# Self-attention start, the passage to cross-attention and the router's start, reordered

**Profile.** One profiled execution on the slowest core, in us unless ns is written; L12 is line 12 of the kernel. 1 busy time (PEld: TensorE's weight loads), 2 busy tenths in 40 slices (PEclk: granted clock), 3 DMA queues, 4 the chain that ended last, 5 costly groups with the idle time before them and its releaser, 6 DMA issues.

```text
span 423.7 us, 17749 instructions
## 1 busy us (share of the span) xinstructions
PE 400.9 (95%) x8039; PEld 313.3 (74%) x8039; DVE 199.5 (47%) x494; ACT 257.1 (61%) x310; POOL 48.8 (12%) x62
## 2 busy tenths in 40 slices
PE   8798799999999999999999999999989999999992
PEld 5574476686686686686686686686868899999991
DVE  2588656446446446446446446445674421111114
ACT  5446656766766766766766766766676326444450
POOL 4402000000000000000000000204020024222003
PEclk9999999999999999999999999999999999999997
DMA  7700202211211211211211211013000021111001
GB/s 205 214 5 2 74 5 76 76 27 53 76 20 61 76 21 59 76 26 54 76 25 54 76 28 52 3 43 114 2 0 2 2 99 51 52 50 51 0 2 50
DMA packets 7102, 21.53 MB, mean 51 GB/s; under 512 B 1145, under 2 KB 3458, under 8 KB 7026
## 3 DMA queue, kind: packets, MB, share of 16 engines
q1 hardware_dynamic: 7026, 20.37, 15.0%
HBM read 19.91 MB, written 0.46 MB: 48 GB/s over the span
## 4 chain that ended last, share of the span: by engine, by line
PE 79%; issue 8%; DVE 5%; ACT 5%; POOL 1%; DMA 1%; POOLq 0%; ACTq 0%; DVEq 0%
PE ps L1177 20%; PE ps L1193 17%; PE ps L1032 10%; PE ps L1023 10%; PE ps L1959 8%; PE ps L1935 6%; PE ps L900 2%; ACT probs L1368 2%; ACT hid L2026 1%; PE ps L713 1%; DMA contexts_or_experts<-in_experts 1%; PE ps L678 1%; DVE inv L840 1%; PE ps L1207 1%; ACT L2026 1%
## 5 line engine op out<-in xcount | busy, mean ns | idle before, releaser
L1368 ACT ACTIVATE probs<-ps,shift 125x896 f32<-125x896 f32 x192 | 179.4, 1005 | 79.8 <-PE ps L1177 79.1
L1177 PE MATMUL ps<-q_own,k_t 32*125 32x224 f32 x1536 | 93.0, 369 | 1.7 <-ACT probs L1368 1.7
L1177 PEld LDWEIGHTS ps<-q_own,k_t 32*125 32x125 f32 x1536 | 65.0, 181 | 38.6 <-ACT probs L1368 28.4
L1193 PEld LDWEIGHTS ps<-probs,values 125*32 125x32 f32 x3072 | 75.2, 110 | 19.0 <-issue 13.4
L1193 PE MATMUL ps<-probs,values 125*32 125x168 f32 (+1 forms) x3072 | 85.9, 260 | 0.2 <-ACT probs L1368 0.2
L2026 ACT ACTIVATE hid<-ps,b 128x512 f32<-128x512 f32 (+1 forms) x72 | 42.8, 636 | 46.6 <-PE ps L1935 46.5
L1959 PE MATMUL ps<-contexts_or_experts,hid 128*128 128x128 f32 x504 | 59.1, 275 | 1.0 <-DVE acc L2124 0.6
L1959 PEld LDWEIGHTS ps<-contexts_or_experts,hid 128*128 128x128 f32 x504 | 58.4, 192 | 1.9 <-ACT hid L2026 1.5
L1042 DVE COPY values<-ps 125x512 f32<-125x512 f32 x46 | 31.8, 692 | 45.8 <-PE ps L1032 45.2
L1032 PE MATMUL ps<-wts,contexts_or_experts 128*32 128x128 f32 (+1 forms) x1536 | 51.2, 274 | 0.8 <-DVE shift L1401 0.8
L1023 PE MATMUL ps<-contexts_or_experts,wts 128*32 128x500 f32 x384 | 49.2, 587 | 1.4 <-DVE q_t L1416 0.7
(11 more groups left out here) (159 smaller groups left out, 239.7 us busy)
## 6 DMA issues: line engine op xcount, KB each, us to landing
contexts_or_experts<-in_ctx_t SPq DMA_DIRECT2D x16, 750.0 KB, 4.4
contexts_or_experts<-in_experts SPq DMA_DIRECT2D x9, 512.0 KB, 3.2
x_and_y_cross<-in_mask SPq DMA_DIRECT2D x1, 656.2 KB, 12.2
const<-in_constants SPq DMA_DIRECT2D x1, 580.0 KB, 12.7
xt<-in_x_t SPq DMA_DIRECT2D x2, 224.0 KB, 2.6
xn<-in_x SPq DMA_DIRECT2D x1, 448.0 KB, 7.1
wts<-in_w_t SPq DMA_DIRECT2D x1, 384.0 KB, 5.1
out<-x_and_y_cross SPq DMA_DIRECT2D x1, 256.0 KB, 2.8
```

The lines of the kernel that those rows point to most:

```text
L1177: last = nc.tensor.matmul(ps[0:KW, bank, at:at + GW], k_t[u][rows_, t * KW:(t + 1) * KW], q_own[u][rows_, :, :].rearrange("p h s -> p (h s ...
L1193: last = nc.tensor.matmul(ps[32 * g:32 * g + 32, OUT_BANK, at:at + w], values[u][0:KW, t, VC * h:VC * h + 32], probs[j % 2][0:KW, bank, fi ...
L1368: nc.scalar.activation(probs[j % 2][0:KW, 2 * pair:2 * pair + 2, :], ps[0:KW, 2 * pair:2 * pair + 2, 0:2 * GW], ACT.Exp, bias=shift[u][0:K ...
```

**Timings so far.**

- median of 3 runs: 425.67 us
- the profiled execution's own time: 425.01 us
- its span in the profile: 423.7 us
- TensorE matmul busy: 400.9 us (95%)
- ScalarE (ACT) busy: 257.1 us (61%)
- VectorE (DVE) busy: 199.5 us (47%)
- GpSimd (POOL) busy: 48.8 us (12%)
- TensorE busy between 52 and 298 us (sequences 1 to 15 of cross-attention, mostly): 244.58 of 246.00 us
- TensorE busy between 8 and 12 us: 2.15 of 4.00 us
- TensorE busy between 36 and 42 us: 3.97 of 6.00 us
- TensorE busy between 308 and 312 us: 2.70 of 4.00 us

**Task.**

```python
x = layernorm(x + self_attention(x))          # scores + slope * distance
x = layernorm(x + cross_attention(x, ctx, mask))   # keys and values from ctx, 16 x 1500 x 128
# feed-forward: 8 experts, the best 2 of each token, and a shared one
routing = softmax(xf @ router_w.T + router_b)
sel_w, sel_idx = top_k(routing, 2)
comb = zeros.at[rows, sel_idx].set(sel_w / sel_w.sum())
out = ffn(xf, shared) + sum(comb[:, e] * ffn(xf, expert_e))
x = layernorm(x + out)
```

**Modification.**

- Self-attention: ScalarE takes the exponential of the slopes first, then the squares of the first half. The second half's queries are evacuated from PSUM by ScalarE, with a bias scaled ahead, and no longer by VectorE, where they stood ahead of the first bound. TensorE multiplies ones by ones five times (128x128, float32, nobody reads them) between the first value projection and the product that spreads the first bound.
- Passage: VectorE takes the largest query of sequence 0 alone (1 of 16 sequences, not 9 at once) before the first bound, the other eight later; the largest key is reduced ahead of it; the shift is computed ahead of `worst`. The second third of the early values goes to bank 6, not 5, and is copied by VectorE, not ScalarE. ScalarE takes the first deviation ahead of the second third of the keys. GpSimd rounds the selectors (`sel`) after its work for all sequences, not in the passage.
- Router: VectorE lowers the logits of the first part (bias, largest, difference) between the reciprocal of the last attention part and the multiplication by it, not after; the code is split into functions for that.

A declaration is left out of the diff.

```diff
@@ -581,7 +582,7 @@
             BOUND_BANK = (6, 5)
             PV_BANK = (6, 5, 6, 5)
             PADS = 7
-            WARM_BANK, WARM_UP = 3, 8
+            WARM_BANK, WARM_UP, KEEP_BUSY = 3, 8, 5
 
             def sync(sp):
                 sp.dma_start(wts[:, WQ1:WV1, :], w_t[:, WQ1:WV1, :]).then_inc(x_in, 16)
@@ -708,9 +709,13 @@
                                     start=(h == 0), stop=(h == 1))
                     last.then_inc(pv_done, 1)
 
+                def keep_busy(n):
+
+                    for _ in range(n):
+                        nc.tensor.matmul(ps[:, WARM_BANK, 0:P], ones[:, :], ones[:, :], start=True, stop=True)
+
                 pe.wait_ge(pads_set, 1)
-                for n in range(WARM_UP):
-                    nc.tensor.matmul(ps[:, WARM_BANK, 0:P], ones[:, :], ones[:, :], start=True, stop=True)
+                keep_busy(WARM_UP)
                 pe.wait_ge(x_in, 48)
                 for a in range(2):
                     if a == 1:
@@ -721,6 +726,7 @@
                 pe.wait_ge(early_in, 16)
                 norms(0)
                 value_projection(0)
+                keep_busy(KEEP_BUSY)
                 spread_terms(0)
                 scores(0)
                 value_projection(1)
@@ -737,6 +743,12 @@
                 products(3)
 
             def scalar(act):
+                def take_q():
+
+                    act.wait_ge(projected, 3)
+                    nc.scalar.activation(q[:, HALF:TOK], ps[:, PROJ[1][0], 0:HALF], ACT.Identity, bias=q_bias[:, 0:1],
+                                         scale=SCALE).then_inc(q_ready, 1)
+
                 def take_k(a):
                     act.wait_ge(projected, 2 * a + 2)
                     for half in range(2):
@@ -748,6 +760,7 @@
                 def square(a):
                     if a == 1:
                         act.wait_ge(norms_done, 2)
+                        act.wait_ge(k_ready, 4)
                     act.wait_ge(q_ready, a + 1)
                     nc.scalar.activation(squares[0], q[:, a * HALF:(a + 1) * HALF], ACT.Square)\
                              .then_inc(squared[a], 1)
@@ -757,14 +770,15 @@
 
                 act.wait_ge(pads_set, 3)
                 nc.scalar.activation(warm[:, :], ones[:, 0:1], ACT.Exp)
-                act.wait_ge(x_in, 48)
-                square(0)
                 act.wait_ge(early_in, 16)
-                act.wait_ge(biases_set, 1)
-                take_k(0)
                 act.wait_ge(rows_in, 16)
                 nc.scalar.activation(factor[:, :], row[:, ROW_SL:ROW_SL + H], ACT.Exp, scale=c("position"))\
                          .then_inc(factor_ready, 1)
+                act.wait_ge(x_in, 48)
+                square(0)
+                act.wait_ge(biases_set, 2)
+                take_k(0)
+                take_q()
                 take_k(1)
                 square(1)
                 for u in range(UNITS):
@@ -776,9 +790,10 @@
                                          ps[:, 0:GROUPS, 0:2 * US * S], ACT.Exp,
                                          bias=shift[:, u // 2:u // 2 + 1]).then_inc(exp_done, 1)
 
-            def take_q(dve, a):
-                dve.wait_ge(projected, 2 * a + 1)
-                nc.vector.tensor_scalar(q[:, a * HALF:(a + 1) * HALF], ps[:, PROJ[a][0], 0:HALF],
+            def take_q(dve):
+
+                dve.wait_ge(projected, 1)
+                nc.vector.tensor_scalar(q[:, 0:HALF], ps[:, PROJ[0][0], 0:HALF],
                                         bias[:, BQ1:BQ1 + 1], SCALE, ALU.add, ALU.mult).then_inc(q_ready, 1)
 
             def bound_terms(dve, a):
@@ -852,12 +867,13 @@
             def vector(dve):
                 nc.vector.memset(mask_max[:, :], 0.0).then_inc(mask_done, 1)
                 dve.wait_ge(x_in, 48)
-                take_q(dve, 0)
+                nc.vector.tensor_scalar(q_bias[:, :], bias[:, BQ1:BQ1 + 1], SCALE, None, ALU.mult)\
+                         .then_inc(biases_set, 1)
+                take_q(dve)
                 dve.wait_ge(early_in, 16)
                 nc.vector.tensor_scalar(k_bias[:, :], c("of_half"), bias[:, BK1:BK1 + 1], None, ALU.mult)\
                          .then_inc(biases_set, 1)
                 set_factors(dve)
-                take_q(dve, 1)
                 bound_terms(dve, 0)
                 take_bound(dve, 0)
                 take_v(dve, 0)
@@ -904,12 +920,17 @@
 
             def take(self, dve, num_bank, den_bank):
 
+                self.invert(dve, den_bank)
+                self.take_values(dve, num_bank)
+
+            def invert(self, dve, den_bank):
                 dve.wait_ge(self.summed, 1)
-                inv = xt[:, self.cols]
-                nc.vector.reciprocal(inv, ps[:, den_bank, 0:self.n]).then_inc(self.inv_ready, 1)
+                nc.vector.reciprocal(xt[:, self.cols], ps[:, den_bank, 0:self.n]).then_inc(self.inv_ready, 1)
+
+            def take_values(self, dve, num_bank):
                 dve.wait_ge(self.inv_ready, 1)
                 dve.wait_ge(self.summed, 2)
-                nc.vector.tensor_tensor(att[:, self.cols], ps[:, num_bank, 0:self.n], inv, ALU.mult)\
+                nc.vector.tensor_tensor(att[:, self.cols], ps[:, num_bank, 0:self.n], xt[:, self.cols], ALU.mult)\
                          .then_inc(self.num_ready, 1)
                 dve.wait_ge(self.num_ready, 1)
                 nc.vector.tensor_scalar(att[:, self.cols], att[:, self.cols], bias[:, BV2:BV2 + 1], None,
@@ -1096,7 +1117,7 @@
             PRODUCT_BANK = (4, 6)
             TURN_BANK = 4
             K0_BANK = (0, 1, 2)
-            V0_BANK = (3, 5, PROJ_BANK)
+            V0_BANK = (3, OUT_BANK, PROJ_BANK)
 
             def batches(eng, body):
 
@@ -1147,9 +1168,9 @@
                 pool.wait_ge(q_ready, 1)
                 for b in range(2):
                     take(b, b)
-                pool.wait_ge(consts_in, 16)
-                nc.gpsimd.tensor_tensor(sel_flat[:, :], c("sel"), ones[:, 0:1].to_broadcast([P, 8 * P]), ALU.mult)\
-                         .then_inc(sel_ready, 1)
+                def round_sel():
+                    nc.gpsimd.tensor_tensor(sel_flat[:, :], c("sel"), ones[:, 0:1].to_broadcast([P, 8 * P]), ALU.mult)\
+                             .then_inc(sel_ready, 1)
 
                 def body(b, u):
                     if there(b + 2):
@@ -1158,6 +1179,7 @@
                             pool.wait_ge(q_ready, 2)
                         take(b + 2, u)
                 batches(pool, body)
+                round_sel()
                 pool.wait_ge(first.turned, 2)
                 add_output_bias(ROW_BO2).then_inc(residual_ready, 1)
 
@@ -1237,11 +1259,12 @@
                 first.turn(pe, 0, TURN_BANK)
                 pe.wait_ge(k0_ready, 2)
                 project_q(0)
+                pe.wait_ge(first.y_ready, 2)
                 early_v(1)
                 pe.wait_ge(terms_ready, 1)
                 sum_terms()
-                pe.wait_ge(v0_ready, 2)
-                pe.wait_ge(first.y_ready, 2)
+                pe.wait_ge(v0_ready, 1)
+                pe.wait_ge(first_sums.att_ready, UNITS)
                 pe.wait_ge(q_ready, 1)
                 pe.wait_ge(q_own_ready, 1)
                 pe.wait_ge(k0_ready, NKC)
@@ -1344,8 +1367,8 @@
 
                 nc.scalar.activation(first_sums.warm[:, :], ones[:, 0:1], ACT.Sqrt)
                 early_keys(0)
+                first.norm.deviation(act, 0)
                 early_keys(1)
-                first.norm.deviation(act, 0)
                 early_keys(2)
                 early_values(0)
                 first.take_turned(act, 0, TURN_BANK)
@@ -1354,7 +1377,6 @@
                 nc.scalar.activation(q_flat[:, 0:PART0], ps[:, Q_BANK[0], 0:PART0], ACT.Identity,
                                      bias=q_bias[:, 0:1], scale=SCALE).then_inc(q_ready, 1)
                 first.norm.deviation(act, 1)
-                early_values(1)
                 nc.scalar.activation(first_sums.warm[:, :], ones[:, 0:1], ACT.Exp)
 
                 def body(b, u):
@@ -1383,8 +1405,14 @@
 
                 def bound_terms(b):
 
+                    largest_of_thirds(b)
+                    scale_terms(b)
+
+                def largest_of_thirds(b):
                     dve.wait_ge(kmax3_ready, NKC * (b + 1))
                     nc.vector.tensor_reduce(k_max[:, :], k_max3[:, :], AX.X, ALU.max).then_inc(kmax_ready, 1)
+
+                def scale_terms(b):
                     dve.wait_ge(kmax_ready, b + 1)
                     nc.vector.tensor_scalar(terms[:, :], c("head"), k_max[:, 0:1],
                                             q_max[:, bass.ds(b, 1)], ALU.mult, ALU.mult)\
@@ -1397,9 +1425,9 @@
                     nc.vector.tensor_reduce(bound[:, :], ps[:, PROJ_BANK, 0:H], AX.X, ALU.max)\
                              .then_inc(bound_ready, 1)
                     dve.wait_ge(bound_ready, b + 1)
-                    nc.vector.tensor_tensor(worst[:, :], worst[:, :], bound[:, :], ALU.max)
```

(35 more changed lines are left out.)

**Estimate beforehand.** TensorE was taken to bound the kernel, with the win in three gaps where it waits for VectorE and ScalarE chains. 0.6 + 1.1 - 0.2 + 0.8 = 2.3 us off 425.67 gave 423.3 us, range 421.8 to 425.2.

**Effect.** Run time went down by 0.6%.

The kernel after takes 422.58 us (median of 9 runs, 421.73 to 424.37), the kernel before 425.25 us (9 runs, 423.2 to 427.03). The ratio is 0.994 with a 95% interval of 0.9921 to 0.9959: 2.67 us by the medians, 1.7 to 3.4 us by the interval (0.0041 and 0.0079 of 425.25). The ratios in this document come with their intervals from the runs of a series and need not equal the quotient of the two medians.

What follows compares the result with a forecast made beforehand.

Steps and rivals of the forecast that it cites:

- a gain of 2.3: Whole kernel: 0.6 at the start, 1.1 in the passage, 0.2 lost by the late rounding, 0.8 in the router, in us.
- Start: Self-attention's first gap: the spreading product near 11.3 instead of 11.93 us, set by the products of ones; 0.6 us won.
- my 1.1 to 1.4: Start's gap: estimated us for the five products of ones at full clock, against 2.36 at the warm-up's pace.
- the terms near 10.3: Start: VectorE should have the bound's terms near 10.3 us, with second queries' evacuation gone and factors set early.
- I expect the products to bring nothing.: Start's gap: the products of ones bring nothing, as the clock showed no fall there before.
- Passage: Before cross-attention: 1.8 us off VectorE's chain, 1.1 counted, as scores and GpSimd's query spreading then hold the first exponential.
- Late rounding: GpSimd's selector rounding, 1.89 us, moves to a stretch where VectorE has slack: at most 0.2 us lost.
- Router: Logits lowered earlier bring their exponential forward by 1.3 us; the choice of experts starts hardly earlier; about 0.8 us stays.

**Why the prediction was right, and where a step missed.**

The forecast was 423.3 us, from a gain of 2.3 (425.67 less 2.3 is 423.37); 422.58 us and 2.67 were measured, the latter from 425.25.

**Main cause.** Three waits of TensorE for chains of small operations were shortened, and the work behind moved up by as much: about 0.6 to 1.0 us in self-attention, 0.99 us in the passage, 0.71 us in the router. The passage's changes alone gave a ratio of 0.9962 and the same 10.8 us from output projection to first exponential (11.76 before); the router's change alone gave 13.47 us instead of 14.20 from the router's product to the first down-projection. In the passage the cause is shown to be one operation on VectorE, `worst` (the running maximum of the bounds, 128x1), that stood ahead of the shift (the bias of the exponentials) while GpSimd rounded the selectors: with `worst` ahead of the shift again and the rounding back beside it, `worst` took 1.76 us, the stretch was 11.75 us again, and the kernel took 423.68 us (ratio 0.9972). The start's new order was not run by itself; its share is read from traces.

A second part of the gain was in no term of the forecast. The mean granted clock was 0.991 or less in 21 of 39 executions of the kernel before, whose median was 425.49 us against 424.48 in the others, and in 1 of 9 of the kernel after. Between executions above 0.991 alone the gain is 1.95 us (424.48 to 422.53); the rest of the 2.67 goes with the lower clock having become rarer. The executions come from different series, so this split is an estimate.

**Start.** Forecast: the spreading product 0.6 us earlier, and the five products of ones (128x128, written into the gap, read by nobody), not the bound's terms, set its time. Right: counted from the landed inputs it came 0.53 us earlier (6.21 to 5.68), and without the products 0.71 us earlier still (4.97). The products took 1.38 us, at the end of my 1.1 to 1.4. The forecast of the terms near 10.3 was too early, they were there at 10.77: the copies of the slopes' factors now fall beside GpSimd's spreading of queries (from 6.70 us, 1.83 us long) and took 0.89 and 0.96 us instead of 0.20 and 0.29. It cost nothing behind the products of ones.

**"I expect the products to bring nothing."** This is the step that missed. In the measured time it can't be told from nothing: taken out, they free 0.71 us and the kernel is no faster (423.12 us, ratio 0.9943 against 0.994). But the reason given, that the granted clock had shown no fall in the kernel before, was read from one execution, and the sum carried 0.6 us through self-attention with no term for a stop of TensorE behind it. Without the products this stop, for which the profile names no releaser, grows from 0.72 to 2.02 us. With them a transfer of instructions shows at 10.8 to 11.2 us after the landed inputs, without them at 11.4 to 12.3, and the stop ends 2.4 to 2.6 us after it; with five tiny products (16 x 1) it came at 10.4. The products also fill the gap. Of the four kernels profiled with nothing in it, one (with the passage's changes alone) had a granted clock of 0.55 for 3.8 us behind it, while the clock stayed at 1.00 from 10 to 20 us in all four that have products of ones there, large or small. Over all executions on record a mean clock of 0.991 or less came in 30 of 68 with nothing in the gap and in 2 of 29 with products there. That it is the products, and not the new order around them, is not shown: with them alone taken out it is 3 of 9 against 1 of 9. The Trainium skill ("TensorE: Matmul & The Clock Gate", What's actually happening) says that the throttled clock is the default and activity releases it; by that rule filling a gap is worth something, and this case's trace agrees as far as the fall to 0.55 behind a gap goes.

**Self-attention behind the start.** The forecast had no term for it. From the spreading product to the output projection it took 17.75 us instead of 18.27: the stop is shorter by 0.65 us (1.37 to 0.72), and some of it is given back, mostly by a wait of 0.88 instead of 0.32 us ahead of the output projection. Over kernels with the old start this stretch and the one ahead of it together took 24.48, 24.05 and 24.28 us, with the new one and the full products 23.43, 23.63 and 23.98 (the last with late inputs): 0.6 us on the mean, so nearly 0.5 of the profile's 1.05 may be the luck of that pair of executions. The forecast's own terms came to 0.53, 0.99, 0 and 0.71, together 2.2 us; what was measured beyond that belongs to this stretch and to the rarer lower clock, and the forecast had neither.

**Passage.** Forecast: 1.8 us off VectorE's chain, 1.1 kept, since the scores take over. Measured: 0.99, and the exponential does wait 0.43 us for the scores. The forecast gave weight to `worst` being held while GpSimd rounds; that is right, and finer than it had it: the shift put ahead of it is not held even with GpSimd's rounding in its old place (39.13, 0.15 us, inside a rounding that ran from 38.98), and the gain is all there (10.77 us). The Trainium skill ("SBUF — State Buffer", Who interferes with whom) says that a VectorE instruction with two SBUF inputs contends with a GpSimd instruction that reads SBUF, and whichever starts first blocks the other; this case's trace agrees: the two-input `worst` took 1.76, 1.70 and 1.20 us beside the rounding, 0.15 without it, and the one-input shift 0.15 beside it.

**Late rounding.** GpSimd rounds the selectors behind cross-attention and no longer in the passage. Forecast: at most 0.2 us lost. From the first exponential to the router's product it took 264.24 us against 264.20: nothing. But it also won nothing once the shift came first: with the rounding alone put back the passage took the same 10.77 us.

**Router.** Forecast: the exponential of the logits 1.3 us earlier, 0.8 kept. Measured: 1.36, of which 0.65 is given back, because the choice of experts is a chain of small operations behind the attention part: TensorE waits 0.46 us for `comb`. It keeps 0.71.

**What to carry to other kernels.**

On an engine that works down a list, put the result that others wait for first and the bookkeeping behind it; here that order alone was worth about 1 us (10.77 against 11.75 us, with GpSimd's rounding beside it both times), and moving the operation of the other engine that collided with it was not needed. Before a chain is shortened, look at what releases the next waiter second last: the scores, the experts' weights and the products of ones took over after 0.5 to 1.4 us each. A wait with no releaser in the profile moves with the number of instructions ahead of it; count the gain behind it, not in front of it, and read small gains from stretches between two events, since the landing of inputs moved whole executions by up to 1.15 us. And look at the granted clock of all executions, not only of the profiled one: here the profiled pair (0.993 both) hid that the lower clock had become rarer.

**What the runs showed of the hardware.**

- TensorE stopped for 0.17 to 2.02 us in the middle of a run of 64 short products (56 columns), always behind the 218th product of its program (the 54th of the run or, with ten instructions more ahead, the 44th), in seven of eight profiled kernels, and went on 2.4 to 2.6 us after one packet of 0.02 MB on the instruction queue. The Trainium skill ("Runtime: NRT & Kernel Launch", Instruction fetch mechanics) says that instructions come in blocks of 16 KiB by a DMA that runs while the current block is executed, mostly hidden; the packet's size agrees, and if the stop is this fetch, which the constant distance suggests and no run isolates, it was not hidden here.
- The granted clock can fall for a few microseconds early in one execution and not in others of the same start: 0.55 from 14.0 to 17.8 us with the passage alone, 1.00 with the router alone. A mean granted clock of 0.991 or less was seen in 30 of 68 executions with nothing in the gap of the start and in 2 of 29 with products of ones there; in the kernel before such executions took 425.49 us against 424.48. The 1.6 us that the slow stretch cost (5.02 against 3.41 us from the first to the second scores) were no more there at the output projection (24.28 against 24.48 us): the stop without a releaser was absent in that execution.
- A two-input VectorE operation on one element a partition took 0.15 us alone and 1.76 us beside GpSimd's rounding; a reduction of PSUM and a one-input operation on one element a partition beside GpSimd took their usual 0.17 and 0.15 us. A one-input copy of 64 elements a partition, beside a GpSimd operation on SBUF, took 0.89 us instead of 0.20.
